# Tokenizer tiles of 128 patches, stores of 112 + 2 rows, and another schedule for splitting expert weights

**Profile.** The page is one execution under the profiler, slowest core; times in us unless marked ns, Lnnn a source line. Parts: engine busy times, 40 slices in busy tenths (PEclk is TensorE's granted clock), DMA queues, the critical chain, the costliest instruction groups (busy, mean ns, idle before and its releaser), DMA issues. The chain is left out here.

```text
span 5454.3 us, 82479 instructions
## 1 busy us (share of the span) xinstructions
PE 3499.4 (64%) x26643; PEld 2080.1 (38%) x26643; DVE 3921.5 (72%) x5353; ACT 1835.6 (34%) x2240; POOL 1164.4 (21%) x876
## 2 busy tenths in 40 slices
PE   2454645111111775799972373299996999999998
PEld 1232323000001553344430131167773555555555
DVE  5677665999997998334347876567776777777775
ACT  1121212211111996566666321011112333333333
POOL 1000000111111442000000000000003666666665
PEclk9677767555555555555555555599997999999999
DMA  8899884644441331222344464022223443344332
GB/s 211 257 253 256 243 225 125 158 119 116 116 123 34 94 91 53 84 95 93 105 146 125 115 189 100 1 63 62 62 59 82 75 77 66 70 75 75 61 60 35
DMA packets 428532, 606.17 MB, mean 111 GB/s; under 512 B 130268, under 2 KB 354824, under 8 KB 415816
## 3 DMA queue, kind: packets, MB, share of 16 engines
q1 hardware_dynamic: 307528, 394.99, 25.8%
q0 software_dynamic: 120832, 208.93, 17.7%
HBM read 405.69 MB, written 197.52 MB: 111 GB/s over the span
## 5 line engine op out<-in xcount | busy, mean ns | idle before, releaser
L637 PE MATMUL s_ps<-kb,qb 16*114 16x228 bf16 x1536 | 121.6, 414 | 659.5 <-DVE absmax L657 626.5
L2149 POOL DMA_INDIRECT out_dram<-ex_o,idx x256 | 488.6, 1909 | 120.3 <-issue 87.4
L2375 DVE SCALAR_TENSOR_TENSOR ex_h<-ex_u_ps,we_unit,ex_g 128x456 f32<-128x456 f32 x384 | 264.8, 690 | 254.0 <-ACT ex_g L2267 245.7
L2267 ACT ACTIVATE ex_g<-ex_g_ps,we_unit 128x456 f32<-128x456 f32 x384 | 245.8, 640 | 574.7 <-PE ex_u_ps L2215 572.0
L1100 ACT ACTIVATE cx_a<-cx_s_ps,scalars 114x1368 int16<-114x1368 f32 x256 | 356.7, 1400 | 188.0 <-PE cx_s_ps L1055 187.0
L656 DVE TENSOR_REDUCE rowmax<-s_ps 114x1824 f32 x192 | 393.1, 2047 | 14.8 <-PE s_ps L637 14.8
L287 DVE TENSOR_REDUCE pooled<-patch_in 112x12 f32<-112x3072 f32 x112 | 371.2, 3344 | 42.4 <-DMA patch_in<-in_patches_dram 42.4
L400 PE MATMUL qv_ps<-xt,w_in_f 96*96 96x456 f32 x512 | 287.5, 731 | 166.6 <-ACT xt L467 150.4
L657 DVE TENSOR_REDUCE absmax<-s_ps 114x1824 f32 x192 | 393.1, 2047 | 0.0
L2227 PE MATMUL ex_o_ps<-we_d_hi,ex_h_hi 128*114 128x192 f16 x1536 | 389.7, 254 | 2.7 <-DVE ex_h_lo L2380 2.7
L888 DVE TENSOR_REDUCE rowsum<-rs_e 114x1824 f32 x192 | 376.3, 2036 | 12.6 <-ACT rs_e L871 12.6
(11 more groups left out here) (332 smaller groups left out, 8941.2 us busy)
## 6 DMA issues: line engine op xcount, KB each, us to landing
patch_in<-in_patches_dram POOLq DMA_DIRECT2D x112, 1344.0 KB, 16.6
qk_columns<-qk SPq DMA_DIRECT2D x32, 684.0 KB, 9.0
qf<-qk_columns SPq DMA_DIRECT2D x256, 85.5 KB, 3.5
kf<-qk_columns SPq DMA_DIRECT2D x256, 85.5 KB, 3.7
context_t<-cx_out SPq DMA_DIRECT2D x32, 684.0 KB, 3.4
mo_c<-context_t SPq DMA_DIRECT2D x32, 684.0 KB, 4.0
h_tokens<-htok SPq DMA_DIRECT2D x32, 342.0 KB
x_columns<-xt SPq DMA_DIRECT2D x32, 342.0 KB
```

The lines of the kernel that those rows point to most:

```text
L2149: nc.gpsimd.indirect_dma_start(out=out_d, out_offset=bass.IndirectOffsetOnAxis(ap=idx[x][:, q * CH + j:q * CH + j + 1], axis=0), in_=o[k % ...
```

**Starting point.**

| what | value |
|---|---|
| time, median of 3 (lowest to highest) | 5476.23 us (5456.28 to 5479.16) |
| profiled execution: time / span | 5455.89 us / 5454.3 us |
| granted clock of TensorE, mean of the span | 0.704 |
| busy: TensorE, VectorE, ScalarE, GpSimd | 3499.4, 3921.5, 1835.6, 1164.4 us |
| patch loads: count, size, median time to landing | 112, 1344.0 KB, 16.6 us |
| VectorE sums of a patch tile: count, mean, busy | 112, 3344 ns, 371.2 us |
| first and last busy time of the patch sums' stage | about 20 to 890 us |

**Task.**

```python
pooled = x.reshape(Bb, Cc, n, K, n, K).sum(axis=(3, 5))       # 64 x 12 x 14 x 14
h = jnp.einsum('bcij,ce->bije', pooled, channel_weights)      # 64 x 196 x 192
h = jnp.concatenate([h, txt], axis=1)
# layernorm(h), q, k and v by w_in, attention, residual, layernorm: hidden_states
scores = jax.nn.sigmoid(x @ gate_weight.T)
topk_score, topk_ids = jax.lax.top_k(scores.T, capacity)      # 16 experts, 1824 tokens each
xg = x[topk_ids]
gate = jax.nn.silu(jnp.einsum('ecd,efd->ecf', xg, Wg))
up = jnp.einsum('ecd,efd->ecf', xg, Wu)
out = jnp.einsum('ecf,edf->ecd', gate * up, Wd) * topk_score[..., None]
y = jnp.zeros((n, d), x.dtype).at[topk_ids.reshape(-1)].add(out.reshape(-1, d))
```

**Change tried.** In the tokenize stage the patch tiles are 128 rows, 98 in all in place of 112; they no longer line up with the groups of four images, so a group brings six or seven tiles (`quad_tiles`), the slots go round by tile number, and the transposed sums lie in a ring of eight groups. The loops of this stage are written out. The stores of h and of v, 114 rows each, are issued as one of rows 0 to 111 and one of rows 112 and 113 (`ROW_CUTS`), and their semaphores count 32 in place of 16. In the expert stage the maxima of the next expert's weights are taken in tiles 0, 1, 2 of chunk 0 (before 1, 3, 5), the power of two in chunk 1, tile 1 (before tile 5), and the six parts of the split from chunk 1, tile 3 to chunk 3, tile 1 (before from chunk 2, tile 1 to chunk 3, tile 5); GpSimd spreads the maxima after the gather, one step earlier in its program.

```diff
-QUAD, QT, QP = BATCH // 4, 7, 112
+QUAD, QT = BATCH // 4, 7
+LOOP = 8
+ROW_CUTS = (slice(0, 112), slice(112, HALF))
...
+def quad_tiles(q):
+    return range(-(-4 * NPATCH * q // 128), -(-4 * NPATCH * (q + 1) // 128))
...
-        xin = kit.sb(ctx, "patch_in", [QP, QT, CHAN * 256], F32)
-        pooled = [kit.sb(ctx, f"pooled{b}", [QP, QT, CHAN], F32) for b in range(2)]
-        pooled_t = kit.sb(ctx, "pooled_t", [CHAN, QT * QP], F32)
+        xin = kit.sb(ctx, "patch_in", [128, QT, CHAN * 256], F32)
+        pooled = [kit.sb(ctx, f"pooled{b}", [128, QT, CHAN], F32) for b in range(2)]
+        pooled_t = kit.sb(ctx, "pooled_t", [CHAN, LOOP * 4 * NPATCH], F32)
...
-        patch_tiles = patches.rearrange("(q t p) x -> t q p x", t=QT, p=QP)
+        patch_tiles = patches.rearrange("(n p) x -> n p x", p=128)
...
-                    sp.dma_start(rows(h_d)[s][i], h[p][s][:]).then_inc(h_out[p][s], 16)
+                    for t in ROW_CUTS:
+                        sp.dma_start(rows(h_d)[s][i, t], h[p][s][t]).then_inc(h_out[p][s], 16)
...
-                sp.dma_start(rows(v_d)[s][i], vv[s][:]).then_inc(v_out[s], 16)
+                for t in ROW_CUTS:
+                    sp.dma_start(rows(v_d)[s][i, t], vv[s][t]).then_inc(v_out[s], 16)
...
-            with sp.Fori(0, QUAD // 2 - 1) as j:
+            for j in range(QUAD // 2 - 1):
                 turn(2 * j + 1, 1, j)
                 turn(2 * j + 2, 0, j + 1)
...
-            with pool.Fori(0, QUAD) as i:
-                for t in range(QT):
-                    pool.wait_ge(pooled_ready, QT * i + t + 1)
-                    pool.sem_inc(pool_turn, 1)
-                    nc.gpsimd.dma_start(xin[:, t], patch_tiles[t][i]).then_inc(x_in[t], 16)
+            for n in range(quad_tiles(QUAD).start):
+                pool.wait_ge(pooled_ready, n + 1)
+                nc.gpsimd.dma_start(xin[:, n % QT], patch_tiles[n]).then_inc(x_in[n % QT], 16)
...
             def pool_tile(q, odd, t):
-                v.wait_ge(x_in[t], 16 * q + 16)
+                n = quad_tiles(q)[t]
+                v.wait_ge(x_in[n % QT], 16 * (n // QT) + 16)
                 if t == 0:
                     v.wait_ge(pt_ready, q + 1)
-                v.tensor_reduce(pooled[odd][:, t], xin[:, t].rearrange("p (c x) -> p c x", c=CHAN), AX.X, ALU.add)\
+                v.tensor_reduce(pooled[odd][:, t], xin[:, n % QT].rearrange("p (c x) -> p c x", c=CHAN), AX.X, ALU.add)\
                     .then_inc(pooled_ready, 1)
 
...
                 def pool_next(*tiles):
                     for t in tiles if not last else ():
-                        pool_tile(i + 1, 1 - odd, t)
+                        if t < len(quad_tiles(i + 1)):
+                            pool_tile(i + 1, 1 - odd, t)
...
-                for t in range(QT):
-                    pe.wait_ge(pooled_ready, QT * q + t + 1 + QT)
-                    mm = pe.transpose(pt_ps[:, t // 4, t % 4 * QP:t % 4 * QP + QP], pooled[odd][:, t],
-                                      kit.ident[0:QP, 0:QP])
+                for t, n in enumerate(quad_tiles(q)):
+                    pe.wait_ge(pooled_ready, n + 1 + QT)
+                    mm = pe.transpose(pt_ps[:, t // 4, t % 4 * 128:t % 4 * 128 + 128], pooled[odd][:, t], kit.ident[:])
...
-                    a = NPATCH * (2 * s + m // 2) + HALF * (m % 2)
+                    a = NPATCH * (4 * (i % LOOP) + 2 * s + m // 2) + HALF * (m % 2)
...
-                act.copy(pooled_t[:, 0:4 * QP], pt_ps[:, 0, 0:4 * QP])
-                act.copy(pooled_t[:, 4 * QP:], pt_ps[:, 1, 0:3 * QP]).then_inc(pt_copied, 1)
+                tiles = quad_tiles(q)
+                a = tiles.start % quad_tiles(LOOP).start * 128
+                rest = (len(tiles) - 4) * 128
+                act.copy(pooled_t[:, a:a + 512], pt_ps[:, 0])
+                act.copy(pooled_t[:, a + 512:a + 512 + rest], pt_ps[:, 1, 0:rest]).then_inc(pt_copied, 1)
...
+LIFT_AT = (1, 1)
+SPLIT_AT = ((1, 3), (1, 5), (2, 1), (2, 3), (2, 5), (3, 1))
...
-                if k % NCHUNK == 0 and coming(i, k) is not None:
-                    spread_max(*coming(i, k))
...
+                new = after(i, k, 1)
+                if exists(*new) and new[1] % NCHUNK == 0 and coming(*new) is not None:
+                    spread_max(*coming(*new))
...
                 gather(k)
+            spread_max(0, 1)
...
-                        if new[1] % NCHUNK >= 2 and f % 2 and coming(*new) is not None:
-                            high_weights(*coming(*new), 3 * (new[1] % 2) + f // 2)
+                        if (new[1] % NCHUNK, f) in SPLIT_AT and coming(*new) is not None:
+                            high_weights(*coming(*new), SPLIT_AT.index((new[1] % NCHUNK, f)))
...
-                        if f % 2 and prep is not None:
+                        if prep is not None:
                             q = new[1] % NCHUNK
-                            if q == 0:
-                                max_weights(*prep, f // 2)
-                            elif q == 1 and f == 5:
+                            if q == 0 and f < 3:
+                                max_weights(*prep, f)
+                            elif (q, f) == LIFT_AT:
                                 lift_weights(*prep)
-                            elif q >= 2:
-                                low_weights(*prep, 3 * (q % 2) + f // 2)
+                            elif (q, f) in SPLIT_AT:
+                                low_weights(*prep, SPLIT_AT.index((q, f)))
```

More of the change, by code:

```diff
@@ L203, in tokenize_phase @@
         xt_out, qk_out, v_out = [[sem(f"{n}_out{s}") for s in range(2)] for n in ("xt", "qk", "v")]
-        pool_turn, sp_turn = sem("tk_pool_turn"), sem("tk_sp_turn")
         mx_ready, gmx_ready = sem("mx_ready"), sem("gmx_ready")
         block = ctx.enter_context(nc.Block())
-        patch_tiles = patches.rearrange("(q t p) x -> t q p x", t=QT, p=QP)
+        patch_tiles = patches.rearrange("(n p) x -> n p x", p=128)
         txt_pairs = txt.rearrange("(i s m) t e -> s i t m e", s=2, m=2)
@@ L216, in load_text @@
                 for s in range(2):
-                    sp.wait_ge(h_out[p][s], 16 * u + 16)
-                    sp.sem_inc(sp_turn, 1)
+                    sp.wait_ge(h_out[p][s], 32 * u + 32)
                     sp.wait_ge(xn_ready, 2 * i + s + 1)
-                    sp.sem_inc(sp_turn, 1)
                     sp.dma_start(h[p][s][REST:HALF, 1:4:2], txt_pairs[s][i]).then_inc(txt_in[p][s], 16)
@@ L250, in _ @@
             sp.dma_start(cw[:], chan_w).then_inc(w_loaded, 16)
-            for o in (*h_out, xt_out, qk_out, v_out):
+            for o in (xt_out, qk_out):
                 for s in range(2):
                     sp.sem_inc(o[s], 16)
+            for o in (*h_out, v_out):
+                for s in range(2):
+                    sp.sem_inc(o[s], 32)
             load_text(0, 0, 0)
             turn(0, 0, 0)
-            with sp.Fori(0, QUAD // 2 - 1) as j:
+            for j in range(QUAD // 2 - 1):
                 turn(2 * j + 1, 1, j)
@@ L261, in _ @@
                 for p in range(2):
-                    sp.wait_ge(h_out[p][s], 16 * (QUAD // 2 + 1))
-                for o in (xt_out, qk_out, v_out):
+                    sp.wait_ge(h_out[p][s], 32 * (QUAD // 2 + 1))
+                for o in (xt_out, qk_out):
                     sp.wait_ge(o[s], 16 * (QUAD + 1))
+                sp.wait_ge(v_out[s], 32 * (QUAD + 1))
         @block.gpsimd
         def _(pool):
-            with pool.Fori(0, QUAD) as i:
-                for t in range(QT):
-                    pool.wait_ge(pooled_ready, QT * i + t + 1)
-                    pool.sem_inc(pool_turn, 1)
-                    nc.gpsimd.dma_start(xin[:, t], patch_tiles[t][i]).then_inc(x_in[t], 16)
+            for n in range(quad_tiles(QUAD).start):
+                pool.wait_ge(pooled_ready, n + 1)
+                nc.gpsimd.dma_start(xin[:, n % QT], patch_tiles[n]).then_inc(x_in[n % QT], 16)
             pool.wait_ge(mx_ready, 1)
@@ L321, in col @@
                 def col(k, p):
-                    return mx[0:p, k].rearrange("p (i s) -> p s i", s=2)[:, s, bass.ds(i, 1)]
+                    return mx[0:p, k, 2 * i + s:2 * i + s + 1]
                 v.wait_ge(qv_copied, 6 * (2 * i + s) + 6 + 2)
@@ L351, in _ @@
             turn(0, 0, 0, True, False)
-            with v.Fori(0, QUAD // 2 - 1) as j:
+            for j in range(QUAD // 2 - 1):
                 turn(2 * j + 1, 1, j, False, False)
@@ L437, in _ @@
             turn(0, 0)
-            with pe.Fori(0, QUAD // 2 - 1) as j:
+            for j in range(QUAD // 2 - 1):
                 turn(2 * j + 1, 1)
@@ L452, in copy_h @@
                 act.wait_ge(h_mixed, n + 1)
-                act.wait_ge(h_out[p][s], 16 * u + 16)
+                act.wait_ge(h_out[p][s], 32 * u + 32)
                 act.wait_ge(xn_ready, n + 1)
@@ L478, in copy_v @@
                 n = 2 * i + s
-                act.wait_ge(v_out[s], 16 * i + 16)
+                act.wait_ge(v_out[s], 32 * i + 32)
```

(2 more changed lines are left out.)

**Estimate beforehand.** Transfers bind the tokenize stage; 100 us off there and 38 us net off the experts take 5476 to 5338, stated as 5335 us. Range: tokenize at 300 GB/s with the whole expert wait gone, to tokenize gaining only 30 us.

**After the run.** Run time went down by 4.9%.

The changed kernel takes 5203.43 us (median of 4, 5199.29 to 5204.31) against 5471.45 us before (median of 4 in the same comparison): ratio 0.9512, 95% interval 0.9489 to 0.9535, some 268 us less.

What follows compares the result with a forecast made beforehand.

Steps and rivals of the forecast that it cites:

- The step that failed: Tokenize stage: 207 MB at 278 GB/s need 745 us, about 770 us expected with start and end: 100 us off.
- the 300 GB/s at which the range ended: Tokenize stage: fast end of the range, 300 GB/s throughout (690 us), with the whole expert wait gone.
- how well the engines are filled: Tokenize stage: bytes stay the same; loads of 128 partitions and stores of 112 plus 2 rows can change DMA engine filling.
- five stalls: Tokenize stage: ScalarE waits 186.6 us for the last store of xt; VectorE then waits 217.3 us for ScalarE's copies.
- a rival: Tokenize stage: extra stores and larger loads lengthen the queue, five stalls become seven, 75 us added, 5513 us; no chance given.
- VectorE's 47 us: Tokenize stage: VectorE loses 14 of 112 reductions of 3.34 us, 47 us, off the path while transfers bind.
- the main term: Expert stage: TensorE's 14 waits for the last part of the weight split, 49.8 us, nearly all go.
- The loss: Expert stage: three maxima behind consecutive gates in one chunk may grow the waits for ex_h, 11.5 us, by about 10 us.

**Why the prediction had the direction and missed the size.**

**The main cause.** Loading patches over all 128 partitions with each transfer is what shortened the tokenize stage most. With loads alone on the engines, a row packet of 12288 bytes took 818 ns in transfers of 112 rows and 468 ns in transfers of 128, and the rate went from 238 to 426 GB/s at a DMA share of 1.01 both times. Over the whole stage the mean fell from 755 to 504 ns, which for 12544 row packets on 16 engines is 197 us less of packet time on each (12544 x 251 ns / 16). With the changed kernel's loads cut into 112 and 16 rows, and nothing else touched, the rate with loads alone fell to 266 GB/s and the kernel went from 5203 to 5327 us. Cut into two halves of 64 rows it was 213 GB/s and 5409 us. Cut by columns into two transfers of 128 partitions each, it kept 418 GB/s and took 5191 us. (These last two are from another comparison, in which the kernel before took 5444.91 us in place of 5471.45 us.) So the number of loads is not the cause, and fewer tiles and written-out loops do not bring the gain without fast loads; what they add beside fast loads was not run.

**The step that failed: a rate taken for a ceiling.** The forecast divided the stage's 207 MB by 278 GB/s, the best stretch of the kernel before, and got 100 us for the tokenize stage; it gave 213.7 us, by the issue of the next stage's first load. Those 278 GB/s had themselves been reached with the slow loads, which the change replaced, and were not the limit even of these: with the stores divided and the loads left alone, the stage ran at 291 GB/s from 100 to 600 us. A stretch near full share shows how fast *these* transfers go. The changed stage averages 308 GB/s from 20 to 700 us, above the 300 GB/s at which the range ended.

**What the forecast did not resolve: which engines.** It wrote of how well the engines are filled, but had no number for the stores. The counts of the 4-byte packets by which a transfer reports fit a store of 114 rows on six of the 16 DMA engines and one of 112 rows on all 16. The kernel before with only its stores of 114 rows divided into 112 and 2 took 5316.64 us against 5454.46 us, and the stage got 126 us shorter. With 114 rows, the packets in flight drop to five to eight, with a peak at six, for 12% of the time from 100 to 600 us; with 112 + 2 this is under 1%. A mean DMA share of 0.91 hid stretches in which only about six engines had work. The repair also had a second effect that the forecast lacked: the unchanged loads' row packets fell from 755 to 693 ns in the mean over the stage.

**The two gains overlap.** The stores alone bring 126 us of the stage. All but the divided stores brings 198 us (the stage behind started at 747.0 us in place of 944.8 us). Together they bring 213.7 us, not 324 us. Once the loads are fast, dividing the stores is worth only 16 us more of the stage; in the kernel's time it is about 20 us (5223.34 us, from 5207.53 to 5229.72, against 5203.43 us). A likely reason, not tested by itself, is that compute is then close behind the transfers: in the changed kernel VectorE is busy 420 of the 500 us between 100 and 600 us.

**Where the long stalls came from.** ScalarE waited in five stalls, 186.6 us in all, for the store of xt. The forecast took them as a sign of a full queue, which was right, and as a rival feared that more stores would add to them. In the longest, the issue of that store held SyncE's queue for 53.6 us. In that time packets of 768 bytes, those of the rows of h and v (two stores of h had just been issued), came at 8 per us, while row packets took about 862 ns. If the small ones lay on six engines, 8 x 0.862 / 6 = 1.15 of them came in the time of one row packet on each. A store of 114 rows is 456 such packets, 76 on each of six engines, and about 28 when 112 rows lie on sixteen. Dividing the stores alone cut the longest issue to 21.7 us, fast loads with stores of 114 rows to 22.1 us, and both together to 0.74 us. So more stores made the queue shorter, the opposite of what the rival feared; that each engine had fewer small packets to work off is the likely reason, as no record shows the engine of a packet.

**VectorE's 47 us.** The forecast put the 14 saved sums of 3.34 us, 47 us, off the path. With 128-row tiles but slow loads (112 and 16) the stage ended 41 us later than with 112-row tiles and divided stores. Its row packets were slower too (717 against 693 ns, worked out 12544 x 24 ns / 16 = 19 us on each engine), so this is no clean test, but no gain of 47 us shows while transfers bind. In the changed kernel VectorE is busy 84% of the middle of the stage; what they are worth there was not measured alone.

**The expert stage: right in size, in part by luck.** The forecast was that 49.8 us of waits for the last part of the weight split go and about 10 us are lost to waits for ex_h, 38 us net. Putting the old schedule back costs 41 us (5244.34 against 5203.43 us), and with it those 14 waits of 3.7 us come back, so the main term was right. The loss did not come from where it was expected: the waits for ex_h fell from 11.5 to 9.4 us in spite of three maxima behind consecutive gates. Instead TensorE waits 24.3 us, 12 times, for gathered tokens. TensorE's busy time in the stage fell from 1213.6 to 1202.6 us (granted clock 0.97 before, 0.98 after), which makes up for part of that. With the old schedule put back the waits for gathered tokens are gone, so they came with the new one; which part of it brings them was not tried. In the chain of work that ended last in this stage, TensorE's products lead in the kernel before; in the changed kernel GpSimd's scatters (14.1%), the scatters' transfers (12.4%) and GpSimd's gathers (10.2%) do.

**What to carry to other kernels.**

Read a DMA share of 1.0 as "never idle", and look at the time of one packet and at the partitions that each transfer reaches before taking its rate for a limit. Load over all 128 partitions in one transfer, if need be with tiles that cut across the logical groups; if a load must be divided, divide its columns, not its rows. Choose the row count of a store so that it spreads over all 16 engines, and judge each such repair at the limit that the others leave: two repairs of the same bottleneck do not add.

**What the runs showed of the hardware.**

The time of a row packet of 12288 bytes while loads run alone, by the rows that one transfer reaches:

```
128 rows                    468 ns    426 GB/s
128 rows, half the columns  238 ns    418 GB/s   (6144 bytes each)
112 rows, then 16           741 ns    266 GB/s
112 rows                    818 ns    238 GB/s
64 rows, then 64            922 ns    213 GB/s
```

The Trainium skill, page "SBUF — State Buffer", section "Door 1: The DMA port swizzle", states that partitions 0 to 63 reach only eight of 16 ports, at about 218 GB/s, and all 128 reach 16, at about 436 GB/s. This case's 213 and 426 GB/s agree. Its page "DMA: Bandwidth & Descriptors", section "The descriptor swizzle", states that in a transfer to 128 partitions each engine writes to a port of its own. Neither gives a rate for 112 rows, and no run here shows which engine wrote to which partition; that engines meet at the same ports there is the likely reading of the table, not shown.

A store of many small rows is slow beside large loads: in the longest stall 431 packets of 768 bytes went out in 53 us, not quite one store of 114 rows (456 packets), beside row packets of 862 ns. If they lay on six engines, small and large packets came about one to one there, and the number of small packets per engine would set how long the store takes; the records do not show the engines.
